# A graph network in FP32R pairs on one core: the first batch's loads put beside the weights' preparation

**Profile.** The page is one execution under the profiler, slowest core; times in us unless marked ns, Lnnn a source line. Parts: engine busy times, 40 slices in busy tenths (PEclk is TensorE's granted clock), DMA queues, the critical chain, the costliest instruction groups (busy, mean ns, idle before and its releaser), DMA issues.

```text
span 2378.4 us, 42968 instructions
## 1 busy us (share of the span) xinstructions
PE 2248.3 (95%) x14426; PEld 1955.2 (82%) x14441; DVE 1947.2 (82%) x5173; ACT 1588.4 (67%) x3507; POOL 661.7 (28%) x383
## 2 busy tenths in 40 slices
PE   4999999999999999999999999999999999999996
PEld 3888888888789887898888988888888888789885
DVE  5577888889788897888888888878888878888886
ACT  3446876468754798457874588645886469755696
POOL 1222223222322223232222232232222222332222
PEclk7999999999999999999999999999999999999999
DMA  6001322013210132001320013201222013110121
GB/s 195 1 1 28 65 58 48 1 34 83 45 37 1 36 88 57 19 2 47 81 61 10 14 47 80 49 10 28 51 69 52 1 28 85 46 40 1 34 52 41
DMA packets 76100, 102.63 MB, mean 43 GB/s; under 512 B 13793, under 2 KB 46561, under 8 KB 75489
## 3 DMA queue, kind: packets, MB, share of 16 engines
q1 hardware_dynamic: 58976, 82.91, 12.6%
q0 software_dynamic: 16896, 16.78, 4.8%
HBM read 57.69 MB, written 8.39 MB: 28 GB/s over the span
## 4 chain that ended last, share of the span: by engine, by line
PE 70%; DVE 16%; ACT 5%; issue 5%; POOL 1%; DMA 1%; POOLq 0%; DVEq 0%; ACTq 0%
PE group_bank L1438 47%; PE scores_bank L1438 10%; PE transposed_bank L1444 9%; DVE probs L1352 2%; PE group_bank L1553 2%; ACT probsT_high L1134 2%; PE group_bank L1444 1%; DVE probsT_low L1359 1%; DVE ln_stats L1178 1%; ACT probs L1126 1%; DVE one_over_count L1264 1%; DVE gate_r L1303 1%; PE group_bank L1521 1%; DVE ln_var L1204 1%; DVE x_nodes L1184 1%
## 5 line engine op out<-in xcount | busy, mean ns | idle before, releaser
L1126 ACT ACTIVATE probs<-probs,negated_row_max 128x512 f32<-128x512 f32 x704 | 512.1, 732 | 99.9 <-DVE negated_row_max L1352 96.5
L1352 DVE CUSTOM_DVE_ANT_0 probs<-scores_bank,mask_bias 128x512 f32<-128x512 f32 x704 | 471.4, 684 | 62.8 <-PE transposed_bank L1444 30.5
L1134 ACT CAST probsT_high<-transposed_bank 128x512 fp32r<-128x512 f32 x704 | 398.7, 592 | 113.7 <-PE transposed_bank L1444 108.1
L1359 DVE TENSOR_TENSOR probsT_low<-transposed_bank,probsT_high 128x512 fp32r<-128x512 f32 x576 | 382.3, 683 | 70.7 <-ACT probsT_high L1134 68.4
L1444 PE MATMUL transposed_bank<-identity,probs 128*128 128x128 f32 x2816 | 397.6, 275 | 9.4 <-ACT probs L1126 3.9
L1444 PEld LDWEIGHTS transposed_bank<-identity,probs 128*128 128x128 f32 x2816 | 321.6, 141 | 60.4 <-issue 19.2
L1059 POOL TENSOR_TENSOR x_nodes<-x_nodes,rows_replicated 128x1024 f32<-128x1024 f32 x80 | 192.0, 2401 | 620.3 <-PE group_bank L1553 486.4
L1048 POOL TENSOR_TENSOR probsT_low<-unsplit,probsT_high 128x512 fp32r<-128x512 f32 x128 | 164.9, 1289 | 708.7 <-ACT unsplit L1140 708.4
L1438 PE MATMUL group_bank<-xT_high,weights_low 128*128 128x512 f32 x512 | 210.7, 411 | 27.1 <-DVE xT_low L1338 25.9
L1438 PE MATMUL scores_bank<-stack_k,stack_q 96*128 96x512 f32 x512 | 199.7, 440 | 10.4 <-DVE negated_row_max L1352 8.0
L1120 ACT ACTIVATE q_high<-group_bank,bias_columns 128x512 fp32r<-128x512 f32 x160 | 111.0, 694 | 142.2 <-PE group_bank L1438 139.4
(11 more groups left out here) (181 smaller groups left out, 5226.3 us busy)
## 6 DMA issues: line engine op xcount, KB each, us to landing
x_unsplit<-in_x SPq DMA_DIRECT2D x16, 512.0 KB, 4.1
x_features<-in_xT SPq DMA_DIRECT2D x16, 512.0 KB, 4.8
labels_T<-in_adjT POOLq DMA_DIRECT2D x16, 512.0 KB, 5.9
mask_bias<-in_adj POOLq DMA_DIRECT2D x16, 512.0 KB, 5.9
stack_q<-q_high SPq DMA_DIRECT2D x128, 64.0 KB, 2.0
stack_k<-q_high SPq DMA_DIRECT2D x128, 64.0 KB, 2.0
stack_q<-xT_high SPq DMA_DIRECT2D x128, 64.0 KB, 2.0
stack_k<-xT_high SPq DMA_DIRECT2D x128, 64.0 KB, 2.0
```

The source lines that it names most:

```text
L1126: nc.scalar.activation(ring(k), ring(k), ACT.Exp, bias=nmax[:, shift_col(k)], scale=-1.0, accum_out=rsum[:, slot(u[1]), u[2], it:it + 1]). ...
L1134: a = nc.scalar.copy(pth[slot(u[1])][:, :, it * P:(it + 1) * P], turned(k).rearrange("p (j i) -> p j i", j=NT))
L1352: nc.vector.tensor_tensor_reduce(out=ring(k), in0=psS[:, n % 2, :], in1=mbias[slot(b)][:, it, :], scale=1.0, scalar=HIGHEST, op0=ALU.add, ...
L1359: nc.vector.tensor_sub(ptl[slot(u[1])][:, :, o], turned(k).rearrange("p (j i) -> p j i", j=NT), f32(pth[slot(u[1])][:, :, o])).then_inc(pt ...
```

**Timings so far.**

| what | before |
|---|---|
| median of 3 runs | 2382.44 us (2377.75 to 2382.79) |
| profiled execution: time | 2380.18 us |
| profiled execution: span | 2378.4 us |
| mean granted TensorE clock | 0.984 |
| TensorE matmul busy | 2248.3 us (95%) |
| VectorE busy | 1947.2 us (82%) |
| ScalarE busy | 1588.4 us (67%) |
| GpSimd busy | 661.7 us (28%) |
| share of TensorE in the chain that ended last | 70% |
| share of VectorE in it | 16% |

**Task.**

```python
def reference(x, adj, ...):     # x [16,512,256] float32, adj [16,512,512] int32
    # layer 0: gated update from labelled neighbours
    weight = mask / (sum(mask, -1) + 1e-8)            # mask = (adj == label), 4 labels
    agg = einsum('dbmn,bnh->bmdh', weight, x)
    out = relu(agg @ Wd.T + bd)
    r, z = sigmoid(...out, x...), sigmoid(...out, x...)
    n = tanh(out @ Wni.T + bni + r * (x @ Wnh.T + bnh))
    x = layernorm((1 - z) * n + z * x)
    # layers 1a, 1b: masked attention, 128-wide q and k, values x, then Wc
    # layer 2: masked attention, 256-wide q, k, v, then Wo + bo
    # layer 3: masked attention, 8 heads of 32, then Wo + bo
    # each: x = layernorm(x + attention(x)) * gamma + beta
    return x
```

**Patch.** Batch 0's four loads (both forms of the adjacency, x and its transpose) are issued inside the first block. The scratch of the preparation moves into slot 1's buffers, from its `mask_bias` on. The raw weights (7680 columns) come in three transfers instead of one, the first (3584 columns) ahead of the replicated rows and of the matrices to be folded, and the pieces of that first transfer are split ahead of the fold. The matmuls on raw weights wait for all three. In the model that makes the order, one duration and the four load times of batch 0 change, and `FIRST` and `HOLD` have new numbers throughout.

```diff
-MM, MM_HALF, TURN = 0.232, 0.119, 0.4
+MM, MM_HALF, TURN = 0.232, 0.119, 0.44
...
-    add("SP", ("x", b), 0.6, used, lag=4.2)
-    add("SP", ("xT", b), 0.6, used, lag=5.0)
-    add("Pool", ("lab", b), 0.9, old(...), lag=6.0)
-    add("Pool", ("adj", b), 0.9, old(...), lag=6.0)
+    add("SP", ("x", b), 0.6, used, lag=4.2 if b else 0.0)
+    add("SP", ("xT", b), 0.6, used, lag=5.0 if b else 0.0)
+    add("Pool", ("lab", b), 0.9, old(...), lag=6.0 if b else 0.0)
+    add("Pool", ("adj", b), 0.9, old(...), lag=6.0 if b else 0.0)
...
 FIRST = {
-    "Pool": {"T3": -940, "adj": -540, "affine0": -600, ...
+    "Pool": {"T3": 1410, "adj": -1540, "affine0": -850, ...
...
 HOLD = {
-    "Pool": {"T3": 0.5, "affine1a": 0.2, "affine1b": 0.1, "z": 0.1},
+    "Pool": {"T3": 0.5, "affine1a": 0.3, "affine1b": 0.1, "affine2": 0.8, "affine3": 0.8, "lab": 0.8, "z": 0.1},
...
-            t, bias_at = sb(f"mask_bias{s}", [P, NT, N], BF16)
+            t, scratch = sb(f"mask_bias{s}", [P, NT, N], BF16)
...
-        raw = sb("weights_raw", [P, RAW], F32, (q_at[0] - 28 * kb))[0]
-        fold_at = q_at[0] - 28 * kb + RAW * 4
+        raw = sb("weights_raw", [P, RAW], F32, scratch)[0]
+        fold_at = scratch + RAW * 4
...
+        edges = [0, COL["q1a"][0], COL["q3"][0], RAW]
+        early = [n for n in range(len(pieces)) if chunk_of(n) == 0]
+        late = [n for n in range(len(pieces)) if chunk_of(n)]
...
             def _(sp):
                 sp.dma_start(bc[:, 0:NB_IN], bcols).then_inc(b_in, 16)
+                sp.dma_start(raw[:, edges[0]:edges[1]], wraw[:, edges[0]:edges[1]]).then_inc(w_in[0], 16)
                 sp.dma_start(rp[:], rep).then_inc(r_in, 16)
                 sp.dma_start(foldr[:].rearrange("p a b c -> p (a b c)"), wfold).then_inc(f_in, 16)
-                sp.dma_start(raw[:], wraw).then_inc(w_in, 16)
+                sp.dma_start(raw[:, edges[1]:edges[2]], wraw[:, edges[1]:edges[2]]).then_inc(w_in[1], 16)
+                sp.dma_start(raw[:, edges[2]:edges[3]], wraw[:, edges[2]:edges[3]]).then_inc(w_in[2], 16)
+                sp.dma_start(xraw[0][:], x[0].rearrange("(t p) d -> p t d", p=P)).then_inc(x_in[0], 16)
+                sp.dma_start(xTf[0][:], xT[0].rearrange("(t p) n -> p t n", p=P)).then_inc(xT_in[0], 16)
...
             def _(pool):
+                nc.gpsimd.dma_start(labT[0][:], adjT[0].rearrange("(t p) n -> p t n", p=P)).then_inc(lab_in[0], 16)
+                nc.gpsimd.dma_start(mbias[0][:], adj[0].rearrange("(t p) n -> p t n", p=P)).then_inc(adj_in[0], 16)
...
             def _(act):
+                act.wait_ge(w_in[0], 16)
+                for n in early:
+                    a, b, _ = pieces[n]
+                    nc.scalar.copy(wh[:, a:b], raw[:, a:b]).then_inc(w_hi, 1)
                 act.wait_ge(f_in, 16)
...
-                act.wait_ge(w_in, 16)
                 act.wait_ge(scales, 4)
-                for n, (a, b, g) in enumerate(pieces):
+                for n in late:
+                    a, b, g = pieces[n]
+                    act.wait_ge(w_in[chunk_of(n)], 16)
...
             def _(dve):
+                for n in early:
+                    a, b, _ = pieces[n]
+                    dve.wait_ge(w_hi, n + 1)
+                    nc.vector.tensor_sub(wl[:, a:b], raw[:, a:b], f32(wh[:, a:b])).then_inc(w_lo, 1)
                 dve.wait_ge(r_in, 16)
                 dve.wait_ge(f_in, 16)
...
             def _(pe):
-                pe.wait_ge(w_in, 16)
+                for n in range(3):
+                    pe.wait_ge(w_in[n], 16)
...
+                    if kind in ("x", "xT") and b == 0:
+                        continue
...
+                    if kind in ("lab", "adj") and k[1] == 0:
+                        continue
```

More of the change, by code:

```diff
@@ L121, in parts_of @@
     used = old("PE", ("ov", o, HEADS - 1, 1))
-    add("SP", ("x", b), 0.6, used, lag=4.2)
-    add("SP", ("xT", b), 0.6, used, lag=5.0)
-    add("Pool", ("lab", b), 0.9, old("PE", ("S", ("3", o, HEADS - 2), NT - 1)), lag=6.0)
-    add("Pool", ("adj", b), 0.9, old("DVE", ("S", ("3", o, HEADS - 1), NT - 1)), lag=6.0)
+    add("SP", ("x", b), 0.6, used, lag=4.2 if b else 0.0)
+    add("SP", ("xT", b), 0.6, used, lag=5.0 if b else 0.0)
+    add("Pool", ("lab", b), 0.9, old("PE", ("S", ("3", o, HEADS - 2), NT - 1)), lag=6.0 if b else 0.0)
+    add("Pool", ("adj", b), 0.9, old("DVE", ("S", ("3", o, HEADS - 1), NT - 1)), lag=6.0 if b else 0.0)
     add("DVE", ("label", b), 1.75, ("Pool", ("lab", b)), used)
@@ L647, in sem @@
             return ctx.enter_context(nc.semaphore(name))
-        b_in, r_in, f_in, w_in, g_in, o_in = (sem(n) for n in ("b_in", "r_in", "f_in", "w_in", "g_in", "o_in"))
+        b_in, r_in, f_in, g_in, o_in = (sem(n) for n in ("b_in", "r_in", "f_in", "g_in", "o_in"))
+        w_in = [sem(f"w_in{n}") for n in range(3)]
+        adj_in = [sem(f"adj_in{s}") for s in range(SLOTS)]
+        lab_in = [sem(f"lab_in{s}") for s in range(SLOTS)]
+        x_in = [sem(f"x_in{s}") for s in range(SLOTS)]
+        xT_in = [sem(f"xT_in{s}") for s in range(SLOTS)]
         id0, id1, spread_done, vrow_zero = sem("id0"), sem("id1"), sem("spread_done"), sem("vrow_zero")
@@ L662, in build @@
                 pieces += [(a + kt * width, a + (kt + 1) * width, bias(by[name], kt)) for kt in range(DT)]
-            elif pieces and pieces[-1][2] is None and a + DT * width - pieces[-1][0] <= 1024:
+            elif pieces and pieces[-1][2] is None and name != "q3" and a + DT * width - pieces[-1][0] <= 1024:
                 pieces[-1] = (pieces[-1][0], a + DT * width, None)
@@ L670, in build, with chunk_of @@
         SHIFTED += [(name, c, "b2", SCALE["3"] if name == "q3" else 1.0) for name in ("q3", "k3", "v3") for c in range(DT)]
+        edges = [0, COL["q1a"][0], COL["q3"][0], RAW]
+        assert all(any(a == e for a, _, _ in pieces) for e in edges[:-1])
+        def chunk_of(n):
+            return sum(pieces[n][0] >= e for e in edges[1:-1])
+        early = [n for n in range(len(pieces)) if chunk_of(n) == 0]
+        late = [n for n in range(len(pieces)) if chunk_of(n)]
         def fold_scale(g):
@@ L827, in signal @@
             return Signal(sem(name), list(keys))
[L830 to L833, removed]
         stack_in = [sem(f"stack_in{r}") for r in range(SLOTS + 1)]
```

**Estimate beforehand.** The prediction took TensorE to bound the kernel nearly everywhere. It summed 5.5 us at the start, some 2 us of priorities and 2 us of clock to 9.5 us, forecasting 2373 us, 2360 to 2385 in 8 cases of 10.

**Effect.** The kernel now needs 0.72% less time.

The changed kernel takes 2365.8 us (median of four runs, 2361.46 to 2366.37) against 2382.61 us before (four runs); the ratio is 0.9928, 95% interval 0.9907 to 0.9948. That is 16.8 us, where 9.5 us were forecast.

What follows compares the result with a forecast made beforehand.

Steps and rivals of the forecast that it cites:

- the start: From the preparation to the first batch matmul, where TensorE idles 14.6 us: 10.5 - 3 - 2 = 5.5 us of gain.
- batch 0's mask 10.5 us earlier: At the start: with its loads out of the wait, batch 0's mask can start at 35 to 36 us.
- a later end of the preparation: At the start: a charge of 2 us because two label loads share the preparation's transfers.
- a batch that is alone: At the start: batch 0 alone fills TensorE poorly while VectorE makes masks and reciprocals, about 3 us given back.
- the sharing: In the preparation: two label loads (2.1 MB of int32) share its transfers, 5.7 us at 368 GB/s, charged as 2 us.
- the order of transfers and splits: In the preparation: splitting starts on the first half of the weights before the fold, so 2 us is charged, not 5.7.
- The step that failed: At the start: taking batch 0's loads out of the wait lets its mask start 10.5 us earlier.
- the 2 us for the priorities: Whole kernel: new priorities reorder the same work, winning only from TensorE's 3 to 4 per cent idle; 2 us, 5 either way.
- The clock term: At the start, where 40 to 50 us runs at half clock: 2 us of gain from the clock rising earlier.
- The strongest way to the other side: Added loads delay fold and weights by 5.7 us and more, more idle time follows: 2387 us; slower by over 0.2%: 0.10.
- The preparation past 42 us: In the slower case: added loads hold fold and weights back, so the preparation ends past 42 us.
- meets 8 us more of idle time: In the slower case: behind the preparation the new order meets 8 us more of idle time, giving 2387 us.

**Why the prediction held in its range and missed in its sum.**

**The main cause of the measured outcome** is one place in VectorE's order that the new priorities changed. In seven of the eight pairs of batches the old order ran the odd batch's first gate step (two VectorE instructions of layer 0's gated update) ahead of the even batch's `xT_low` (the low FP32R part of its transposed features), on which TensorE waited (25.9 us in seven waits) and behind which it ran partly at half clock. With nothing but these steps swapped, the kernel before took 2350.4 us instead of 2380.8 (its median when it was run again beside this experiment); with them swapped back, the changed kernel took 2395.6 us instead of 2365.8. So the place is worth 30 us either way. The measured gain of 16.8 us is about what was left of it: 30 us, less 18 us that the rest of the new order costs, and some 5 us more from the earlier loads.

**Only the size of the start was right, and by terms that were off.** The prediction forecast 5.5 us there: batch 0's mask 10.5 us earlier, less 2 us for a later end of the preparation and 3 us because a batch that is alone fills TensorE poorly. The mask came 6.8 us earlier, since the preparation ended 4.0 us later (38.84 instead of 34.81 us). With the fold's matrices back ahead of the weights, and the splits back behind the fold, it ended at 37.4 us; with the label loads held back until the weights had landed, at 36.3 us. So the sharing cost 2.6 us and the order of transfers and splits, which the prediction took for a relief, another 1.5. Its 5.7 us for the sharing mixed two counts: it set the 2.1 MB that the label loads read against 368 GB/s, a rate in which the profile counts each load with the 512 KB that it writes. For both that is 1.05 MB, 2.9 us by that rate (an estimate). The 3 us of a batch that is alone were not lost: with the new order in both, the early loads moved the first store by 7.0 us (from 325.4 to 318.4), as much as the mask (from 46.2 to 39.2).

**The step that failed hid behind that: an early input is worth nothing in an order that does not use it.** The prediction took the gain of the loads as theirs alone. With the new loads and the old order the kernel took 2379.6 us against 2380.6 before (ratio 0.9996, 0.9986 to 1.0005), because both VectorE and TensorE then had batch 1's label work next and waited 6.5 and 4.7 us for it. The store of batch 0's result came 1.7 us earlier. The new order alone moved it by 3.9 us, both together by 10.9. In the time of the whole kernel the loads add about 5 us on top of the new order (0.9928 against 0.9951). The two intervals overlap, so that this size is not settled.

**The step that missed the most was the 2 us for the priorities.** "New priorities only reorder the same work and can win from these 3 to 4 per cent" took the idle time as a pool that an order can hardly move. Alone, the new order brought 11.7 us (ratio 0.9951, 0.9936 to 0.9966), outside the 5 us either way that the prediction allowed around its 2. This is itself a difference of two large terms: the swap brings 30 us, and the rest of the new order costs 18 us (2368.1 us with all of it, 2350.4 us with the swap alone, the loads being as before in both).

The traces of these two kernels put the cost in the later pairs: between the stores of batches 0 and 12 they differ by 20.6 us (1713.5 against 1692.9), while the first store comes 3.9 us earlier with the new order, which has no 4.6 us wait at 135 us. From 180 to 2300 us TensorE is idle for 68.1 us with all of the new order and for 54.3 us with the swap alone. In the changed kernel the short waits are 13.2 us on `q_low` (the low part of the queries), 12.0 and 9.9 us on `probsT_low` and 9.7 us on `probs` (attention weights). Of the 13.2 us, 10.6 come from a place like the old one: VectorE's label instructions of the odd batches now run beside GpSimd's and ahead of `q_low`, and `label_above` takes 2.9 us there instead of 0.7. No run moved these steps, so what that place costs isn't shown, and which priorities make the other waits wasn't tried either. TensorE's idle time in the steady part, 68.3 us before and 70.0 us after, shows nothing of all this.

**Why one wait of 4 us costs that much.** Two things meet. VectorE's gate instructions take 2.87 and 2.71 us beside GpSimd's `x_nodes` instructions and 0.69 us each where GpSimd is idle. Each ends some 0.55 us behind the GpSimd instruction that was running (415.04 against 414.49, 417.78 against 417.24). `xT_low`, of which one input comes from PSUM, is not slowed: with the swap alone two took 1.29 us, the second of them beside a GpSimd instruction on `x_nodes` (from 412.08 us on). This is what the Trainium skill, "SBUF — State Buffer", section "Who interferes with whom", states: a VectorE instruction with two SBUF inputs contends with a GpSimd instruction that reads SBUF, and the one that comes second is blocked until the other ends. The trace agrees for the gate step (2.87 us). And behind the hole TensorE's clock is at 1.2 GHz for a while: the granted clock was 0.83 and 0.75 in the two stretches of 4 us there. With the swap alone the same matmuls were busy for 12.7 us less and the mean granted clock was 0.991 instead of 0.984. The Trainium skill, "TensorE: Matmul & The Clock Gate", section "HAM oscillation — how this bites in real kernels", describes the same pattern, a wait that returns in each round of a loop and throttles the engine anew each time.

**The clock term** of 2 us, for a clock that rises earlier at the start, had the right sign and told half of it. The mean granted clock rose from 0.984 to 0.991. Twice the distance from full clock, times the span, gives 76 us at half clock before and 43 us after. Of these 33 us, 14 lie in the first 180 us, by the same working (clock 0.91 and 0.95), and the rest in the pairs behind. No run shows what the 14 us are worth in time.

**The strongest way to the other side** had two parts. The preparation past 42 us didn't come (38.8). The new order that "meets 8 us more of idle time" did, in its rest: that costs 18 us, covered by the 30 us of the swap.

That the time lay in the range was luck in good part, as errors offset each other: the start was given too early a mask and a price for a batch alone that did not come, and the order was priced at 2 us where terms of 30 and -18 us stood. Not tried: the swap alone together with the new loads.

**What to carry to other kernels.**

In a kernel of fixed orders, do not price an order by the idle time of the bound engine. List its longest waits, and for each that recurs ask what the releasing engine did just before; here one such place, 25.9 us in seven waits, was worth 30 us when two steps changed places. Moving a load earlier pays only if the order behind it works on what has landed. And when new priorities come as a whole, take them apart: here one move by itself brought 30 us, and all the new numbers together 11.7 us.

**What the runs showed of the hardware.**

- A VectorE instruction on two SBUF operands of 128x512 took 2.87 us where it started 0.08 us behind a GpSimd instruction of 2.40 us, and 0.69 us alone. One with a PSUM operand was not slowed.
- A VectorE instruction with one SBUF operand was slowed too: `label_above` (bf16, 128x2048) took 2.88 us where it started 0.93 us behind a GpSimd instruction of 3.25 us, and 0.68 us alone.
- Two label loads beside the weights' transfers moved the end of the preparation by 2.6 us, 2.5 us by the run that held them back. In the profile a load that converts int32 to bf16 counts with what it writes (512 KB each, 1.05 MB for both); at the 368 GB/s of the stretch that is 2.9 us, an estimate.
- A recurring wait of 4 us cost 4.5 us of a pair's time (27.0 us over the six pairs between the stores of batches 0 and 12), even though the step that was moved behind got waits of its own.
